# The last stage of a graph kernel, two tiles of nodes at a time: pairs in the transpose, the eviction, the product and the residual addition

## The chip, the cores and the metric

The program runs on one core of a Trainium2 chip. The metric is the device time of one execution in microseconds (us), taken as the median of several runs. The core has five engines with queues of their own: TensorE (PE; its weight loads are listed apart as PEld), VectorE (DVE), ScalarE (ACT), GpSimd (POOL) and SyncE (SP), which here only starts transfers. They wait for each other by semaphores.

## The reference, cut to what matters

Two graph layers over 50,000 nodes with 256 features, each followed by a residual addition and a layer norm. The change touches only the end of the second one:

```
x = h @ Wc
msg = x[row] * norm[:, None]
out = segment_sum(msg, col, num_segments=N) + bc
...
x = _layernorm(x + out)
```

`row` and `col` hold the edges and one loop from each node to itself. Because the sum over edges is linear, the kernel sums first and multiplies by `Wc` afterwards: per node, its own row times a factor, plus the summed rows of its edges, then the product with `Wc`, plus `bc`, plus the node's row, then the layer norm.

## The kernel before

The program runs in stages with a barrier between them. The last one begins near 2870 us of the trace and handles 98 blocks of four tiles; a tile is 128 nodes (one per partition) by 256 features, so there are 392 tiles. Its buffers hold four blocks (`SL = 4`), and its loops are unrolled by 16 tiles (`U = 16`). Per tile:

- SyncE loads the block's node rows into `xin` (shown as x1in); GpSimd gathers the summed edge rows into `gin` by four indirect transfers a block, after ScalarE has refilled that slot with a template (`refill`, L1630) and VectorE has copied the indices (`indices`, L1668).
- VectorE makes `mix` = node row times factor plus edge sum (`mix_rows`, L1677).
- TensorE transposes `mix` in two 128x128 halves into bank 0 or 1 (`transpose`, L1613). Each is one matrix record in the trace.
- ScalarE evicts the two halves into `rt` (`evacuate`, L1644).
- TensorE multiplies both halves by `wc` into one of banks 2 to 5 (`project`, L1621). Both products are fp32, and each shows as two records, so there are four a tile. A last product of three rows, the bias as three bf16 parts times ones, adds `bc` to the 256 columns (L1623).
- VectorE adds the node row into `y` (`add_residual`, L1685), takes statistics (`stats`, L1689; `aggregate`, L1695), and once a block the reciprocal of the deviation (`scale`, L1701; the root is ScalarE's `std`, L1651) and the shift (`shifts`, L1707).
- ScalarE writes the normalised tile into `xo` (`finish`, L1658), and SyncE stores the block.

The order on each engine is written out by `pipeline`: at each turn an engine takes the listed steps, each for the tile `lag` turns back. TensorE does the transposes of tile g and then the product of tile g-2; VectorE does the mix of a tile and then the addition of the tile four behind it (lags 12 and 16), its statistics at lag 17, the aggregation at 18.

The bias parts `bc_parts` are made in an earlier stage, near 796 us, and put into place by three small transfers of SyncE (L751).

Of the kernel before, what the change touches and what calls it, by code (L numbers as in the profile page):

```python
# [8 lines left out]
BF16 = mybir.dt.bfloat16  # L9
# [5 lines left out]
P = 128  # L15
N = 50000
E = 25000
D = 256
# [47 lines left out]
def wait_reuse(eng, sem, count):  # L66

    if not isinstance(count, int) or count > 0:
        eng.wait_ge(sem, count)
# [17 lines left out]
def build(nc, x, edge_index_cols, edge_dst_cols, edge_next_cols, dst_runs, edge_attr_t,  # L87
# [12 lines left out]
    with ctx:  # L100
        def sb(name, shape, dt=FP32, stack=ctx):
            return stack.enter_context(nc.sbuf_tensor(name, shape, dt))
# [23 lines left out]
        wc = sb("wc", [P, A, D])  # L126
        bgat = sb("bgat", [P, D + 1])
        out_bias = sb("out_bias", [P, D])
        bc_parts = sb("bc_parts", [3, D], BF16)
        ones3 = sb("ones3", [3, P], BF16)  # L130
        v_diff = sb("v_diff", [P, A, 4 * H], FP32R)
        v_dst = sb("v_dst", [P, A, 4 * H], FP32R)
# [555 lines left out]
        with s_ph as ph:  # L688
# [42 lines left out]
            with nc.Block() as block:  # L731
                @block.sync
                def _(sp):
                    hold(sp, s_zeroed, 2, sp_gate)
                    sp.dma_start(s_self[0:SP_ROWS, :], scores[0:H, :].rearrange("h (k c) -> (h k) c", k=K)).then_inc(s_score_load, 16)
                    sp.dma_start(s_edge[0:SP_ROWS, :], scores[H:2 * H, :].rearrange("h (k c) -> (h k) c", k=K)).then_inc(s_score_load, 16)
                    sp.dma_start(self_lo[0:SP_ROWS, :], scores[2 * H:3 * H, :].rearrange("h (k c) -> (h k) c", k=K)).then_inc(s_score_load, 16)
                    sp.dma_start(edge_lo[0:SP_ROWS, :], scores[3 * H:4 * H, :].rearrange("h (k c) -> (h k) c", k=K)).then_inc(s_score_load, 16)
                    sp.dma_start(wpre[:, :], edge_pre.rearrange("o (p c) -> (o p) c", p=P)).then_inc(s_pre_load, 16)
                    for to, of in w_loads:  # L740
                        sp.dma_start(to, of).then_inc(s_wts, 16)
                    sp.dma_start(same_row, same_p[0:K, :]).then_inc(s_same_out, 16)
                    hold(sp, s_sig, 1, sp_gate)
                    sp.dma_start(edge_w, wpre[:, :]).then_inc(s_wstore, 16)
                    hold(sp, s_wstore, 16, sp_gate)
                    hold(sp, s_exp, 2, sp_gate)
                    sp.dma_start(s_edge[SP_ROWS:RP, :], edge_w.rearrange("p c -> (p c)").rearrange("(k c) -> k c", k=K)
                                 ).then_inc(s_wload, 16)
                    hold(sp, s_bc, 1, sp_gate)
                    for i in range(3):  # L750
                        sp.dma_start(bc_parts[i:i + 1, :], bc_16[:, i, :]).then_inc(s_bc_put, 16)  # L751
                    hold(sp, s_bc_put, 48, sp_gate)
                    hold(sp, s_same_out, 16, sp_gate)

                @block.gpsimd
# [802 lines left out]
        with ExitStack() as ph:  # L1558
# [2 lines left out]
            fill = sb("fill_e", [P, TB, ROW], stack=ph)  # L1561
            gin = sb("gin_e", [P, SL, TB, ROW], stack=ph)
            mix = sb("mix", [P, 4, D], stack=ph)
            rt = sb("rt_e", [P, 4, A, P], stack=ph)
            y = sb("y_e", [P, SL, TB, D], stack=ph)
            xo = sb("xo_e", [P, SL, TB, D], stack=ph)
            st = sb("st_e", [P, 4, 6], stack=ph)
# [4 lines left out]
            with nc.Block() as block:  # L1572
                @block.sync
                def _(sp):
                    def load(b, s, q, last):
                        hold(sp, e_y, TB * (b + 1 - SL), sp_gate)
                        sp.dma_start(xin[:, s, :, :], node_rows(x1_tab, b, D, last)).then_inc(e_x[s], 16)

                    def store(b, s, q, last):
                        hold(sp, e_fin, TB * (b + 1), sp_gate)  # L1580
                        if last:

                            hold(sp, e_out[s - 1], 16 * (q + 1), sp_gate)
                        sp.dma_start(node_rows(out, b, D, last), xo[:, s, :, :]).then_inc(e_out[s], 16)
                    blocks(sp, SL, [(0, load), (E_BEHIND, store)])
                    for s in range(SL):
                        hold(sp, e_out[s], 16 * len(range(s, NB, SL)), sp_gate)
# [18 lines left out]

                @block.tensor
                def _(pe):
                    def transpose(g, r, q):
                        pe.wait_ge(e_mix, g + 1)  # L1610
                        wait_reuse(pe, e_rt_sb, g - 1)
                        for a in range(A):
                            last = nc.tensor.transpose(bank[r % 2][:, a * P:(a + 1) * P], mix[:, r % 4, a * P:(a + 1) * P],  # L1613
                                                       ident[:, :])
                        last.then_inc(e_rt, 1)

                    def project(g, r, q):
                        pe.wait_ge(e_rt_sb, g + 1)
                        wait_reuse(pe, e_y, g - 3)
                        for a in range(A):  # L1620
                            nc.tensor.matmul(bank[2 + r % 4][:, 0:D], rt[:, r % 4, a, :], wc[:, a, :], start=a == 0, stop=False)  # L1621

                        last = nc.tensor.matmul(bank[2 + r % 4][:, 0:D], ones3[:, :], bc_parts[:, :], start=False, stop=True)  # L1623
                        last.then_inc(e_o, 1)
                    pipeline(pe, NT, U, 2, [(0, transpose), (2, project)])

                @block.scalar
                def _(act):
                    def refill(s):
                        nc.scalar.activation(gin[:, s, :, :], fill[:, :, :], ACT.Copy).then_inc(e_fill, 1)  # L1630

                    def refill_used(g, r, q):
                        if r % TB == TB - 1:
                            act.wait_ge(e_mix, g + 1)
                            refill(r // TB)

                    act.wait_ge(e_tmpl, 2)
                    for s in range(SL):
                        refill(s)

                    def evacuate(g, r, q):
                        act.wait_ge(e_rt, g + 1)
                        wait_reuse(act, e_o, g - 3)
                        nc.scalar.activation(rt[:, r % 4, :, :], bank[r % 2][:, 0:D].rearrange("p (a e) -> p a e", a=A), ACT.Copy  # L1644
                                             ).then_inc(e_rt_sb, 1)

                    def std(g, r, q):
                        if r % TB == TB - 1:
                            s = r // TB
                            act.wait_ge(e_agg, g + 1)  # L1650
                            nc.scalar.activation(rstd[:, s, :], mv[:, s, :, 1], ACT.Sqrt, bias=eps_col[:, 0:1]).then_inc(e_std, 1)  # L1651

                    def finish(g, r, q):
                        s, t = r // TB, r % TB
                        if t == 0:
                            act.wait_ge(e_shift, SL * q + s + 1)
                            wait_reuse(act, e_out[s], 16 * q)
                        nc.scalar.activation(xo[:, s, t, :], y[:, s, t, :], ACT.Identity, bias=shift[:, s, t:t + 1],  # L1658
                                             scale=rstd[:, s, t:t + 1]).then_inc(e_fin, 1)
                    pipeline(act, NT, U, U, [(0, evacuate), (7, std), (1, refill_used), (13, finish)])  # L1660

                @block.vector
                def _(dve):
# [7 lines left out]
                    def mix_rows(g, r, q):  # L1671
                        s, t = r // TB, r % TB
                        if t == 0:
                            dve.wait_ge(e_rows[s], 16 * TB * (q + 1))
                            dve.wait_ge(e_x[s], 16 * (q + 1))
                        wait_reuse(dve, e_rt, g - 3)
                        nc.vector.scalar_tensor_tensor(mix[:, r % 4, :], xin[:, s, t, :], gin[:, s, t, D:D + 1],  # L1677
                                                       gin[:, s, t, 0:D], ALU.mult, ALU.add).then_inc(e_mix, 1)

                    def add_residual(g, r, q):  # L1680
                        s, t = r // TB, r % TB
                        dve.wait_ge(e_o, g + 1)
                        if t == 0:
                            wait_reuse(dve, e_fin, g + TB - U)
                        nc.vector.tensor_tensor(y[:, s, t, :], xin[:, s, t, :], bank[2 + r % 4][:, 0:D], ALU.add).then_inc(e_y, 1)  # L1685

                    def stats(g, r, q):
                        dve.wait_ge(e_y, g + 1)
                        nc.vector.bn_stats(st[:, r % 4, :], y[:, r // TB, r % TB, :]).then_inc(e_mv, 1)  # L1689

                    def aggregate(g, r, q):
# [11 lines left out]
                    def shifts(g, r, q):  # L1703
                        if r % TB == TB - 1:
# [1 line left out]
                            dve.wait_ge(e_rstd, SL * q + s + 1)  # L1706
                            nc.vector.scalar_tensor_tensor(shift[:, s, :], mv[:, s, :, 0], -1.0, rstd[:, s, :],  # L1707
                                                           ALU.mult, ALU.mult).then_inc(e_shift, 1)
                    pipeline(dve, NT, U, U, [(IDX_AHEAD_E, mix_rows), (IDX_AHEAD_E + 4, add_residual), (IDX_AHEAD_E + 5, stats),
                                             (IDX_AHEAD_E + 6, aggregate), (IDX_AHEAD_E + 8, scale), (IDX_AHEAD_E + 9, shifts),  # L1710
                                             (0, indices)])


# [40 lines left out]
```

## Time and profile before

| | |
|---|---|
| runs shown | 3458.55 us median of 3 (3449.05 to 3458.6) |
| the profiled execution | 3461.0 us, of which 3459.2 us are the span of the trace |
| last stage, first product to last bias product | 2882.4 to 3449.8 us, 567.4 us |
| TensorE busy in that stretch | all of it, at a granted clock of 1.00 |
| VectorE, ScalarE, GpSimd busy there | 498.9, 437.5, 392.6 us |

The first line is what a measurement compares; the trace belongs to the second. Busy time counts an engine's instructions, also where one overlaps the next. Granted clock 1.00 is 2.4 GHz, 0.5 is 1.2 GHz.

### The profile page before, as it was taken

What the parts mean: (1) busy time and instruction counts of PE and PEld (TensorE: products, weight loads), DVE (VectorE), ACT (ScalarE), POOL (GpSimd) and SP (SyncE); (2) the same over time, 40 slices, a digit from 0 to 9 for tenths busy, and PEclk for the clock granted to TensorE, in tenths of its full rate; (3) what the DMA queues carried; (4) which work ended last, traced back from release to release, by engine and by line L of the source; (5) the groups of instructions that cost most, each with busy time, mean ns of one, the idle gap of its engine ahead of it and who ended that gap; (6) DMA issues with size and microseconds to landing.
All of it is one profiled execution on the core that took longest, in us unless ns stands there. A gap on an engine that the chain in (4) does not pass through costs nothing. (4 is left out here: it accounts for less than half of the span.)

```text
span 3459.2 us, 70049 instructions
## 1 busy us (share of the span) xinstructions
PE 3010.9 (87%) x16813; PEld 2414.8 (70%) x16813; DVE 2559.4 (74%) x6439; ACT 1810.1 (52%) x4341; POOL 1933.8 (56%) x1896
## 2 busy tenths in 40 slices
PE   6999999952999999999999938888874557999998
PEld 5777777731888888888888837777764555666665
DVE  5666666657677777777777739999994556888887
ACT  3777777741233223323323316666664555777777
POOL 6555555512255555555555554555547776777774
PEclk7999999975999999999999969999996778999999
DMA  6777777740022222222222128888877885777776
GB/s 215 264 267 275 271 270 268 267 134 30 26 66 66 58 66 67 58 66 66 57 66 67 51 92 298 303 295 293 295 256 196 229 231 178 217 218 217 220 217 195
DMA packets 264737, 604.55 MB, mean 175 GB/s; under 512 B 41097, under 2 KB 136850, under 8 KB 264550
## 3 DMA queue, kind: packets, MB, share of 16 engines
q1 hardware_dynamic: 198526, 464.76, 39.8%
q0 software_dynamic: 65856, 139.12, 14.6%
q8 instruction: 22, 0.36, 0.0%
q14 instruction: 37, 0.30, 0.0%
q10 hardware_dynamic: 296, 0.00, 0.0%
HBM read 409.45 MB, written 237.08 MB: 187 GB/s over the span
## 5 line engine op out<-in xcount | busy, mean ns | idle before, releaser
L1082 DVE SCALAR_TENSOR_TENSOR acc<-bank,beta_cols_sb,acc 128x256 f32<-128x256 f32 x1176 | 510.0, 478 | 327.2 <-PE bank L1148 310.9
L1146 PE MATMUL bank<-w_hi,hi 128*128 128x512 f32 x1568 | 615.1, 392 | 12.2 <-POOL lo L997 12.2
L1148 PE MATMUL bank<-w_hi,lo 128*128 128x512 f32 x1568 | 611.4, 390 | 0.0
L1147 PE MATMUL bank<-w_lo,hi 128*128 128x512 f32 x1568 | 611.0, 390 | 0.0
L1047 ACT ACTIVATE acc<-bank,beta_cols_sb 128x256 f32<-128x256 f32 x392 | 164.7, 473 | 656.3 <-PE bank L1148 646.9
L1600 POOL DMA_INDIRECT gin_e<-gcn_tab,lidx_e x392 | 399.7, 1020 | 160.7 <-issue 138.6
L1026 POOL DMA_INDIRECT node_tab<-grow,put_idx x196 | 195.8, 999 | 442.4 <-DVE put_idx L1126 388.8
L1621 PE MATMUL bank<-wc,rt_e 128*128 128x256 f32 x1568 | 404.9, 381 | 0.0
L1146 PEld LDWEIGHTS bank<-w_hi,hi 128*128 128x128 f32 x1568 | 295.0, 188 | 72.0 <-issue 12.4
L1148 PEld LDWEIGHTS bank<-w_hi,lo 128*128 128x128 f32 x1568 | 294.8, 188 | 61.3
L1147 PEld LDWEIGHTS bank<-w_lo,hi 128*128 128x128 f32 x1568 | 295.2, 188 | 59.6
L1316 PE MATMUL bank<-cwo_hi,rt_hi 128*128 128x256 f32 x784 | 245.4, 313 | 95.3 <-DVE rt_lo L1368 89.3
L279 POOL DMA_INDIRECT xs<-in_x,idx x196 | 197.4, 1007 | 214.8 <-issue 211.2
L1359 ACT ACTIVATE xo<-y,shift,rstd 128x256 f32<-128x256 f32 x392 | 221.8, 591 | 162.1 <-DVE shift L1408 162.1
L443 DVE TENSOR_TENSOR xn_lo<-bank,xn_hi 128x512 fp32r<-128x512 f32 x196 | 133.9, 683 | 203.2 <-ACT xn_hi L600 203.2
L1621 PEld LDWEIGHTS bank<-wc,rt_e 128*128 128x128 f32 x1568 | 268.3, 191 | 20.6
L531 PE MATMUL bank<-m_hi,xn_hi 128*128 128x258 f32 x784 | 240.6, 307 | 16.2 <-DVE nrow L453 16.1
L1282 POOL TENSOR_TENSOR xb<-xin,out_bias 128x1024 f32<-128x1024 f32 x98 | 233.4, 2381 | 22.9 <-issue 5.4
L1316 PEld LDWEIGHTS bank<-cwo_hi,rt_hi 128*128 128x128 f32 x784 | 153.5, 196 | 132.6 <-issue 132.4
L279 POOL DMA_INDIRECT xd<-in_x,idx x196 | 202.7, 1034 | 64.5 <-issue 52.6
L1444 POOL DMA_INDIRECT xr<-x_tab,idx_d x196 | 195.7, 999 | 73.9 <-issue 57.9
L1658 ACT ACTIVATE xo_e<-y_e,shift_e,rstd_e 128x256 f32<-128x256 f32 x392 | 230.3, 590 | 0.5 <-DVE shift_e L1707 0.5
(244 smaller groups left out, 7769.8 us busy)
## 6 DMA issues: line engine op xcount, KB each, us to landing
node_tab<-nrow SPq DMA_DIRECT2D x98, 520.0 KB, 3.8
rin<-node_tab SPq DMA_DIRECT2D x98, 520.0 KB, 5.4
x_tab<-xo SPq DMA_DIRECT2D x98, 520.0 KB, 3.4
xn<-in_x SPq DMA_DIRECT2D x98, 512.0 KB, 3.7
xin<-in_x SPq DMA_DIRECT2D x98, 512.0 KB, 6.2
x1in<-x_tab SPq DMA_DIRECT2D x98, 512.0 KB
out_x<-xo_e SPq DMA_DIRECT2D x98, 512.0 KB, 2.8
gcn_tab<-trow SPq DMA_DIRECT2D x49, 520.0 KB, 5.0
```

The source lines that it names most:

```text
L279: nc.gpsimd.indirect_dma_start(out=rows[:, s, t, :], out_offset=None, in_=x[:, :], in_offset=bass.IndirectOffsetOnAxis(ap=idx[:, s, c:c + ...
L531: nc.tensor.matmul(to, xn_hi[:, i % 2, k, a, :], m1_hi[:, a, :], start=a == 0, stop=False)
L1082: nc.vector.scalar_tensor_tensor(acc[:, t % 2, h, :], bank[n][:, h * D:(h + 1) * D], beta_cols_sb[:, 2 * n + h, bass.ds(u, 1)], acc[:, t % ...
L1146: nc.tensor.matmul(bank[n][:, :], hi[:, s, a, e], w_hi[:, a, w], start=a == 0, stop=False)
L1147: nc.tensor.matmul(bank[n][:, :], hi[:, s, a, e], w_lo[:, a, w], start=False, stop=False)
L1148: last = nc.tensor.matmul(bank[n][:, :], lo[:, s, a, e], w_hi[:, a, w], start=False, stop=a == A - 1)
L1282: nc.gpsimd.tensor_tensor(xb[:, s, :, :], xin[:, s, :, :], out_bias[:, :].unsqueeze(1).to_broadcast([P, TB, D]), ALU.add).then_inc(c_xb, 1)
L1316: nc.tensor.matmul(to, rt_hi[:, r % RT, a, :], cwo_hi[:, a, :], start=a == 0, stop=False)
L1359: nc.scalar.activation(xo[:, s, t, 0:D], y[:, s, t, :], ACT.Identity, bias=shift[:, s, t:t + 1], scale=rstd2[:, s, t:t + 1]).then_inc(c_fi ...
L1600: nc.gpsimd.indirect_dma_start(out=gin[:, s, t, :], out_offset=None, in_=gcn_tab[:, :], in_offset=bass.IndirectOffsetOnAxis(ap=lidx[:, s, ...
L1621: nc.tensor.matmul(bank[2 + r % 4][:, 0:D], rt[:, r % 4, a, :], wc[:, a, :], start=a == 0, stop=False)
L1658: nc.scalar.activation(xo[:, s, t, :], y[:, s, t, :], ACT.Identity, bias=shift[:, s, t:t + 1], scale=rstd[:, s, t:t + 1]).then_inc(e_fin, 1)
```

## The change

Transpose, eviction, product and addition now work on pairs of tiles. Four transposes fill one bank of 512 columns; one ScalarE instruction evicts it; one bias product of 512 columns opens the output bank (`bc_parts` holds the bias twice, side by side, so that SyncE starts six small transfers instead of three); the eight `wc` records of two tiles follow; one VectorE addition of 512 columns closes the pair. `mix` and the statistics stay per tile. `rt` has eight slots instead of four, and several lags grow by one turn: the statistics from 17 to 18, the aggregation to 19, `scale` to 21, `shifts` to 22, `std` to 8, `finish` to 14.

```diff
-                    pipeline(pe, NT, U, 2, [(0, transpose), (2, project)])
+                    def transpose_pair(g, r, q):
+                        if r % 2 == 1:
+                            pe.wait_ge(e_mix, g + 1)
+                            wait_reuse(pe, e_rt_sb, PU * q + r // 2 - 1)
+                            for k in range(2):
+                                for a in range(A):
+                                    last = nc.tensor.transpose(bank[r // 2 % 2][:, k * D + a * P:k * D + (a + 1) * P],
+                                                               mix[:, (r - 1) % 4 + k, a * P:(a + 1) * P], ident[:, :])
+                            last.then_inc(e_rt, 1)
+
+                    def project_pair(g, r, q):
+                        if r % 2 == 1:
+                            pe.wait_ge(e_rt_sb, PU * q + r // 2 + 1)
+                            wait_reuse(pe, e_y, PU * q + r // 2 - 3)
+                            to = bank[2 + r // 2 % 4]
+                            nc.tensor.matmul(to[:, :], ones3[:, :], bc_parts[:, :, :].rearrange("p k d -> p (k d)"),
+                                             start=True, stop=False)
+                            for k in range(2):
+                                for a in range(A):
+                                    last = nc.tensor.matmul(to[:, k * D:(k + 1) * D], rt[:, (r - 1) % 8 + k, a, :], wc[:, a, :],
+                                                            start=False, stop=k == 1 and a == A - 1)
+                            last.then_inc(e_o, 1)
+                    pipeline(pe, NT, U, 2, [(0, transpose_pair), (2, project_pair)])
...
                     def evacuate(g, r, q):
-                        act.wait_ge(e_rt, g + 1)
-                        wait_reuse(act, e_o, g - 3)
-                        nc.scalar.activation(rt[:, r % 4, :, :], bank[r % 2][:, 0:D].rearrange("p (a e) -> p a e", a=A), ACT.Copy
-                                             ).then_inc(e_rt_sb, 1)
+                        if r % 2 == 1:
+                            act.wait_ge(e_rt, PU * q + r // 2 + 1)
+                            wait_reuse(act, e_o, PU * q + r // 2 - 3)
+                            nc.scalar.activation(of_pair(rt, r, 8), bank[r // 2 % 2][:, :], ACT.Copy).then_inc(e_rt_sb, 1)
...
                     def add_residual(g, r, q):
-                        s, t = r // TB, r % TB
-                        dve.wait_ge(e_o, g + 1)
...
+                        if r % 2 == 1:
+                            s, t = r // TB, r % TB - 1
+                            dve.wait_ge(e_o, PU * q + r // 2 + 1)
...
+                            nc.vector.tensor_tensor(y[:, s, t:t + 2, :].rearrange("p t d -> p (t d)"),
+                                                    xin[:, s, t:t + 2, :].rearrange("p t d -> p (t d)"),
+                                                    bank[2 + r // 2 % 4][:, :], ALU.add).then_inc(e_y, 1)
...
-                    pipeline(dve, NT, U, U, [(IDX_AHEAD_E, mix_rows), (IDX_AHEAD_E + 4, add_residual), (IDX_AHEAD_E + 5, stats),
-                                             (IDX_AHEAD_E + 6, aggregate), (IDX_AHEAD_E + 8, scale), (IDX_AHEAD_E + 9, shifts),
+                    pipeline(dve, NT, U, U, [(IDX_AHEAD_E, mix_rows), (IDX_AHEAD_E + 4, add_residual), (IDX_AHEAD_E + 6, stats),
+                                             (IDX_AHEAD_E + 7, aggregate), (IDX_AHEAD_E + 9, scale), (IDX_AHEAD_E + 10, shifts),
                                              (0, indices)])
```

On TensorE, at the start of the last stage, the program before reads (L1613 transposes, L1621 the `wc` products, L1623 the bias product):

```order
L1613 MATMUL bank<-ident,mix 128x128 x6
L1621 MATMUL bank<-wc,rt_e 128x256 x2
L1623 MATMUL bank<-bc_parts,ones 128x256
L1613 MATMUL bank<-ident,mix 128x128 x2
L1621 MATMUL bank<-wc,rt_e 128x256 x2
```

And of the change (L1616 transposes, L1625 bias, L1629 `wc` products):

```order
L1616 MATMUL bank<-ident,mix 128x128 x8
L1625 MATMUL bank<-bc_parts,ones 128x512
L1629 MATMUL bank<-wc,rt_e 128x256 x4
L1616 MATMUL bank<-ident,mix 128x128 x4
L1625 MATMUL bank<-bc_parts,ones 128x512
```

The bias product has moved from behind the `wc` products of a tile, where a transpose followed it, to ahead of those of a pair, where a `wc` product follows it; there is one where there were two.

On VectorE, inside the unrolled loop of the last stage, from one addition of the program before to the one after next (L1677 mix, L1685 addition, L1701 the reciprocal):

```order
L1685 TENSOR_TENSOR y_e<-x1in,bank 128x256
L1689 BN_STATS st_e<-y_e 128x6
L1695 BN_AGGR mv_e<-st_e 128x2
L1677 SCALAR_TENSOR_TENSOR mix<-x1in,gin_e 128x256
L1685 TENSOR_TENSOR y_e<-x1in,bank 128x256
L1689 BN_STATS st_e<-y_e 128x6
L1695 BN_AGGR mv_e<-st_e 128x2
L1701 RECIPROCAL rstd_e<-rstd_e 128x4
L1677 SCALAR_TENSOR_TENSOR mix<-x1in,gin_e 128x256
L1685 TENSOR_TENSOR y_e<-x1in,bank 128x256
```

And of the change, from one addition to the next (L1685 mix, L1694 addition, L1712 the reciprocal, L1675 the copy of indices):

```order
L1694 TENSOR_TENSOR y_e<-x1in,bank 128x512
L1700 BN_STATS st_e<-y_e 128x6
L1706 BN_AGGR mv_e<-st_e 128x2
L1685 SCALAR_TENSOR_TENSOR mix<-x1in,gin_e 128x256
L1700 BN_STATS st_e<-y_e 128x6
L1706 BN_AGGR mv_e<-st_e 128x2
L1712 RECIPROCAL rstd_e<-rstd_e 128x4
L1675 COPY lidx_e<-last_sb 128x4
L1685 SCALAR_TENSOR_TENSOR mix<-x1in,gin_e 128x256
L1694 TENSOR_TENSOR y_e<-x1in,bank 128x512
```

Between two additions there stood one mix; now both mixes of a pair stand there, the statistics of two tiles, and in this place the reciprocal and the copy of indices.

## Rows read from the trace of the kernel before

**Rows 1.** The page, part 4: the chain that ended last, by line.
```profile
PE bank L1621 10%; PE bank L1613 4%; PE bank L1623 2%; DMA gin_e<-gcn_tab,lidx_e 0%; ACT xo_e L1658 0%; DVE mix L1677 0%; DVE lidx_e L1668 0%; ACT gin_e L1630 0%; POOL gin_e L1600 0%; DVE st_e L1689 0%; ACTq L1572 0%; DVE y_e L1685 0%; ACT rstd_e L1651 0%; POOLq L1600 0%; DVE mv_e L1695 0%
```

**Rows 2.** Busy time by stretch, last stage; the first row names the columns.
```profile
core 0: us, PE busy (x) PEld busy (x) DVE busy (x) ACT busy (x) POOL busy (x), PEclk, DMA share, GB/s
2882.40:3449.80 567.40, 567.37 (x2740) 369.46 (x2738) 498.89 (x1844) 437.49 (x968) 392.57 (x385) 1.00 0.69 210
```

**Rows 3.** Timeline, TensorE, one tile: start us, duration us, instructions merged (x).
```profile
3303.95 0.28 PE L1623 MATMUL bank<-bc_parts,ones 3*128 3x256 bf16 x1
3304.16 0.44 PE L1613 MATMUL bank<-ident,mix 128*128 128x128 f32 x2
3304.43 1.03 PE L1621 MATMUL bank<-wc,rt_e 128*128 128x256 f32 x4
...
3302.20 0.38 PE L1621 MATMUL bank<-wc,rt_e 128*128 128x256 f32 x1
...
3305.40 0.28 PE L1623 MATMUL bank<-bc_parts,ones 3*128 3x256 bf16 x1
```

**Rows 4.** Timeline, TensorE, the stage's end, where no transpose follows the bias.
```profile
3446.95 0.28 PE L1623 MATMUL bank<-bc_parts,ones 3*128 3x256 bf16 x1
3447.16 0.48 PE L1621 MATMUL bank<-wc,rt_e 128*128 128x256 f32 x1
3447.48 0.59 PE L1621 MATMUL bank<-wc,rt_e 128*128 128x256 f32 x2
```

**Rows 5.** Timeline, TensorE, an earlier stage: a product of 256 columns, then four transposes.
```profile
2121.38 0.28 PE L1318 MATMUL bank<-cwo_hi,rt_lo 128*128 128x256 f32 x1
2121.49 0.60 PE L1305 MATMUL bank<-ident,rin 128*128 128x128 f32 x4
2121.72 0.38 PE L1305 MATMUL bank<-ident,rin 128*128 128x128 f32 x2
```

**Rows 6.** Timeline, VectorE, the last stage.
```profile
3302.87 0.16 DVE L1668 COPY lidx_e<-last_sb 128x4 int32 x1
3302.94 0.48 DVE L1677 SCALAR_TENSOR_TENSOR mix<-x1in,gin_e 128x256 f32<-128x256 f32 x1
3304.09 0.45 DVE L1677 SCALAR_TENSOR_TENSOR mix<-x1in,gin_e 128x256 f32<-128x256 f32 x1
3304.46 0.41 DVE L1685 TENSOR_TENSOR y_e<-x1in,bank 128x256 f32<-128x256 f32 x1
3304.79 0.42 DVE L1689 BATCH_NORM_STATS2 st_e<-y_e 128x6 f32<-128x256 f32 x1
3305.12 0.16 DVE L1695 BATCH_NORM_AGGREGATE mv_e<-st_e 128x2 f32<-128x6 f32 x1
3305.20 0.45 DVE L1677 SCALAR_TENSOR_TENSOR mix<-x1in,gin_e 128x256 f32<-128x256 f32 x1
3305.71 0.42 DVE L1685 TENSOR_TENSOR y_e<-x1in,bank 128x256 f32<-128x256 f32 x1
3306.68 0.18 DVE L1701 RECIPROCAL rstd_e<-rstd_e 128x4 f32<-128x4 f32 x1
3306.85 0.48 DVE L1677 SCALAR_TENSOR_TENSOR mix<-x1in,gin_e 128x256 f32<-128x256 f32 x1
```

**Rows 7.** Two lines, 512 columns from a bank: ns min/median/max, first and last start.
```profile
L443 DVE TENSOR_TENSOR xn_lo<-bank,xn_hi x196: 668/690/693, 42.1 to 730.3; 128x512 fp32r<-128x512 f32 x196
L1497 ACT ACTIVATE trow<-bank x98: 572/577/598, 2619.2 to 2866.0; 128x512 f32<-128x512 f32 x98
```

**Rows 8.** Waits from 2800 to 3430 us: waited for; us in total, times, longest.
```profile
DVE mix L1677 <- issue: 10.5, 21, 0.5
```

**Rows 9.** Timeline, GpSimd, the stage before: one gather of many back to back.
```profile
2700.59 0.99 POOL L1444 DMA_INDIRECT xr<-x_tab,idx_d  x1 [0.30 <-issue]
```

**Rows 10.** Timeline, SyncE's queue around 800 us.
```profile
795.99 1.89 SPq L751 DMA_DIRECT2D bc_parts<-bc  x3
850.63 0.82 SPq L977 DMA_DIRECT2D dt<-diff_t  x2
```

More of the change, by code:

```diff
@@ L128, in build @@
         out_bias = sb("out_bias", [P, D])
-        bc_parts = sb("bc_parts", [3, D], BF16)
+        bc_parts = sb("bc_parts", [3, 2, D], BF16)
         ones3 = sb("ones3", [3, P], BF16)
@@ L750, in _ @@
                     for i in range(3):
-                        sp.dma_start(bc_parts[i:i + 1, :], bc_16[:, i, :]).then_inc(s_bc_put, 16)
-                    hold(sp, s_bc_put, 48, sp_gate)
+                        for half in range(2):
+                            sp.dma_start(bc_parts[i:i + 1, half, :], bc_16[:, i, :]).then_inc(s_bc_put, 16)
+                    hold(sp, s_bc_put, 96, sp_gate)
                     hold(sp, s_same_out, 16, sp_gate)
@@ L1563, in build @@
             mix = sb("mix", [P, 4, D], stack=ph)
-            rt = sb("rt_e", [P, 4, A, P], stack=ph)
+            rt = sb("rt_e", [P, 8, A, P], stack=ph)
             y = sb("y_e", [P, SL, TB, D], stack=ph)
@@ L1575, in load @@
                     def load(b, s, q, last):
-                        hold(sp, e_y, TB * (b + 1 - SL), sp_gate)
+                        hold(sp, e_y, 2 * (b + 1 - SL), sp_gate)
                         sp.dma_start(xin[:, s, :, :], node_rows(x1_tab, b, D, last)).then_inc(e_x[s], 16)
@@ L1608, in _ @@
                 def _(pe):
[L1609 to L1624, printed above, removed]
@@ L1659, in finish @@
                                              scale=rstd[:, s, t:t + 1]).then_inc(e_fin, 1)
-                    pipeline(act, NT, U, U, [(0, evacuate), (7, std), (1, refill_used), (13, finish)])
+                    pipeline(act, NT, U, U, [(0, evacuate), (8, std), (1, refill_used), (14, finish)])
                 @block.vector
@@ L1675, in mix_rows @@
                             dve.wait_ge(e_x[s], 16 * (q + 1))
-                        wait_reuse(dve, e_rt, g - 3)
+                        if r % 2 == 0:
+                            wait_reuse(dve, e_rt, PU * q + r // 2 - 1)
                         nc.vector.scalar_tensor_tensor(mix[:, r % 4, :], xin[:, s, t, :], gin[:, s, t, D:D + 1],
@@ L1680, in add_residual @@
                     def add_residual(g, r, q):
-                        s, t = r // TB, r % TB
-                        dve.wait_ge(e_o, g + 1)
-                        if t == 0:
-                            wait_reuse(dve, e_fin, g + TB - U)
-                        nc.vector.tensor_tensor(y[:, s, t, :], xin[:, s, t, :], bank[2 + r % 4][:, 0:D], ALU.add).then_inc(e_y, 1)
+                        if r % 2 == 1:
+                            s, t = r // TB, r % TB - 1
+                            dve.wait_ge(e_o, PU * q + r // 2 + 1)
+                            if t == 0:
+                                wait_reuse(dve, e_fin, g - 1 + TB - U)
+                            nc.vector.tensor_tensor(y[:, s, t:t + 2, :].rearrange("p t d -> p (t d)"),
+                                                    xin[:, s, t:t + 2, :].rearrange("p t d -> p (t d)"),
+                                                    bank[2 + r // 2 % 4][:, :], ALU.add).then_inc(e_y, 1)
                     def stats(g, r, q):
-                        dve.wait_ge(e_y, g + 1)
+                        dve.wait_ge(e_y, PU * q + r // 2 + 1)
                         nc.vector.bn_stats(st[:, r % 4, :], y[:, r // TB, r % TB, :]).then_inc(e_mv, 1)
```

## The prediction

> **What bounds the kernel now.** I read the chain that ended last first. In the last stage it runs through three lines and all of them are TensorE's: products, transposes, bias [rows 1]. The busy time by stretch says the same: from the first product at 2882.4 us to the last bias at 3449.8 TensorE is busy for 567.37 of 567.40 us at a granted clock of 1.00, so at the upper level, 2.4 GHz [rows 2]. VectorE is next with 498.89 us (88%), ScalarE has 77%, GpSimd 69%, the DMA engines 69%. So the stage lasts as long as TensorE's sequence of instructions: 567.4/392 = 1.45 us a tile, 2.90 a pair, 5.80 a block of four. No other stage is touched but for three small transfers.
>
> The timeline of one tile gives the pieces, start to start [rows 3]: bias to first transpose 0.21, the two transposes 0.27, then four product records 0.217 apart ((1.03 - 0.38)/3, the four merged and one alone), and from the fourth to the bias 0.32. Sum 0.21 + 0.27 + 0.65 + 0.32 = 1.45. The reader is to see that the bias product costs far more than its columns. A product of 256 columns in one pass takes 0.11 until the next start in an earlier stage, and so does each of four transposes behind it (the third starts 0.23 after the first) [rows 5]; here the step into the bias takes 0.32 instead of 0.217 (0.10 more), the step out of it 0.21 instead of 0.11 (0.10 more), and the two transposes behind it 0.27 instead of 0.22. That is 0.25 us of surcharge a tile for going from fp32 to the three-row bf16 product and back.
>
> **The change, part by part.** I call the transposes of a pair T1 to T4 and its product records P1 to P8.
>
> *TensorE.* Per pair the columns stay the same; what changes is how often the surcharge is paid, and what follows the bias.
> - T1 to T4: 3 x 0.11 = 0.33 [rows 5].
> - T4 to bias: 0.11 and the surcharge of 0.10 that a product pays before the bias [rows 3]; 0.21. No row shows this step. Without the surcharge it is 0.11, which would give 196 x 0.10 = 20 us more; with double surcharge it is 0.31. I take 0.21, since what the bias waits for is the fp32 work ahead of it, which is there either way.
> - Bias to P1: 0.21 [rows 4] and 256 more columns, 0.11 [rows 5]; 0.32.
> - P1 to P2: 0.32 (3447.48 - 3447.16); the first product behind a bias lasts 0.48 instead of 0.38 [rows 4].
> - P2 to P8 and P8 to the next T1: 7 x 0.217 = 1.52. Here a transpose follows a product directly. In the earlier stage that step shows no surcharge (2121.38 to 2121.49, and transposes 0.11 apart behind it) [rows 5]; the other end is the 0.05 that transposes behind a bias lose.
>
> Sum 2.70 us a pair against 2.90, both rounded alike. If TensorE stays the only bound: 196 x 0.20 = 39 us.
>
> Beside this stands a rule that speaks against the gain. The Trainium skill, TensorE: Matmul & The Clock Gate, section Back-to-back issue gap, puts an isolated warm matmul at N/2.4 + 2.5 ns. By it two bias products of 256 columns cost 2 x 109 ns and one of 512 costs 216, so merging would save 2 ns a pair, 0.4 us in all. The rows here disagree: the bias takes a tile 0.36 us more than its absence would.
>
> *VectorE, the look-ahead.* Before, TensorE needed a mix two tiles after the addition that stands ahead of it in VectorE's queue; VectorE had 2 x 1.45 us for the work of one tile. Now let E be the end of P8 of pair m. At E the addition of pair m may start; behind it stand, in order, statistics, aggregation, a mix, statistics, aggregation and the second mix of pair m+3. T1 of pair m+3 waits for that mix, and comes one pair period later. TensorE reaches that T1 at E - 0.16 (P8 lasts 0.38, T1 of pair m+2 follows its start by 0.22) + 2.70 = E + 2.54.
>
> The chain, each step the distance to the next start [rows 6]: from the end of a bias product (3305.40 + 0.28) to the addition 0.03 [rows 3, 6]; the addition of 512 columns 0.60; statistics 0.33; aggregation 0.08; mix 0.37; statistics 0.33; aggregation 0.08; the last mix, whole, 0.47 and 0.03 to TensorE. The 0.60 is the 0.69 of a 512-column addition from a bank [rows 7] less the 0.09 by which the next instruction overlaps (0.42 - 0.33); its bounds are 0.60 (0.33 and 0.27 for 256 more columns) and two old additions, 0.66. In a pair with the shift, counted like the copy of indices (0.07), the chain is 2.39; in a pair with reciprocal (0.17, 3306.68 to 3306.85) and copy it is 2.56.
>
> A T1 that finds its mix late can't have its weights loaded ahead, 0.06 more. So the first kind is ready at E + 2.45, in time. The second is ready at E + 2.62, 0.08 late, once a block. I count the block at 2 x 2.70 + 0.08 = 5.48 us instead of 5.80: 98 x 0.32 = 31.4 us.
>
> VectorE's loop branch costs 0.5 us each time round, 21 such waits [rows 8]. Now an aggregation stands ahead of the branch, not the reciprocal that waits for ScalarE; the sequencer is let go when the addition starts, and 0.60 + 0.33 of work covers the 0.5. I count nothing; without that cover 24 rounds cost 12 us.
>
> *The others.* ScalarE does the same columns in half the evictions, so at most its 437 us of now [rows 2], 81% of the shorter stage; its eviction is needed a whole pair later. The reciprocal's root comes behind that eviction: T4, which lasts 0.27 (0.38 for two less 0.11 [rows 5]), ends at E - 0.16 + 0.33 + 0.27 = E + 0.44, the eviction takes 0.58 [rows 7], which leaves 0.8 us for a root of four columns before VectorE asks for it at E + 1.82. GpSimd's gathers can stand 0.99 + 0.30 apart [rows 9], 5.2 us a block, below 5.48; they would bind only if TensorE fell under that, so they cap the gain at 98 x 0.6 = 59 us. DMA share goes from 0.69 to about 0.73. The three added transfers lie behind three that take 1.89 us, and the queue's next work comes at 850.63, 50 us later [rows 10]: hidden; if not, 2 us.
>
> *The ends.* The first T1 waits for a second mix (0.37); at the end the last addition is longer by 0.27 and a second statistics and aggregation stand behind it (0.41): 1.1 us lost.
>
> Sum: 31.4 - 1.1 = 30.3 us less. In the trace's own frame that is 3461.0 - 30.3 = 3430.7 us. The profiled execution is 2.5 us above the median of the runs, 3458.55; there it is 3428 us.
>
> **The rivals.**
> - *TensorE alone sets the pace* and VectorE is never late (chain of the second kind under 2.48): 39 - 1.1 = 38 us less, 3420. For it: the copy after the reciprocal may follow faster than the mix does now. Against it: 0.17 is what stands in the row.
> - *VectorE is late in every pair*, by waits of its sequencer or the branch. When late, two pairs take the chain + 0.06 + 2.86 (T1 to the end of P8: 2.70 - 0.22 + 0.38). With chains 0.2 longer (mean 2.68) a block takes 5.60: 19.6 - 1.1, 3440. The uncovered branch (12 us) gives the same.
> - *The surcharge goes with the columns*, so that one product of 512 pays what two of 256 paid: nothing is saved, 3459. The rule of the Trainium skill above comes to the same time by another way. Against it: the two steps of 0.10 are at the bias's edges, and nothing in the rows grows with columns.
> - *Slower*: the look-ahead decides. The block breaks even where the mean chain reaches 5.80 - 2.92 = 2.88 us, 0.40 above mine. If VectorE's sequencer, which now stands at the addition until P8 ends, paid the 0.5 of [rows 8] in every pair, the mean is 2.98, the block 5.90, and the time 9.8 + 1.1 = 11 us longer, 3469. Against it: before, the 0.5 shows 21 times, not behind each waited addition (3305.71 follows its bias by 0.03).
>
> **How the numbers follow.** About 0.3%, 10 us, is what can be told from no change. Forecast (3428, its own range 3423 to 3433) 0.42; TensorE alone 0.23; late in every pair 0.17; nothing saved 0.08; slower 0.10. The first three are faster by more than 10 us, 0.82, less 0.02 for the upper tail of the third: 0.80 faster, 0.10 within, 0.10 slower. The range takes in the first three and half of the missing surcharge at T4: 3412 to 3448; what is left out is 0.18.
>
> **What would show it.** In the profile after: T4 to bias 0.21, bias to P1 0.32, P1 to P2 0.32, products 0.217 apart, T1 0.22 behind P8 in one pair and about 0.3 in the other; a pair 2.70 to 2.78 us; a stretch of some 537 us instead of 567.4; VectorE idle before most additions; TensorE waiting for the mix once a block, hardly elsewhere. I am wrong if T4 to bias costs 0.11 or 0.31, if TensorE waits for mixes in every pair, or if GpSimd's gathers stand back to back with the mixes waiting for them.

## The result, and the profile after

| | before | changed |
|---|---|---|
| median of 5 runs, us | 3456.12 (3449.05 to 3458.6) | 3420.39 (3416.86 to 3428.46) |
| ratio, 95% interval | | 0.9901 (0.9885 to 0.9916) |
| profiled execution, us | 3461.0 | 3416.86 |
| last stage, start of first to start of last `wc` record | 2882.4 to 3449.2 | 2873.7 to 3404.6 |
| that is, a pair of tiles | 566.8/196 = 2.892 | 530.9/196 = 2.709 |

The changed kernel is 35.7 us faster by the medians, 35.9 us in the last stage of the two traces. The two profiled executions lie 44 us apart, but 8.7 us of that are ahead of the last stage, where only three small transfers were added; runs of one kernel spread that far (3449.05 to 3458.6 before).

The chain that ended last, by line (part 4 of the page of the changed kernel), is still TensorE's, as in [rows 1]:

```profile
PE bank L1629 11%; PE bank L1616 3%; PE bank L1625 2%; DMA gin_e<-gcn_tab,lidx_e 0%; ACT xo_e L1665 0%; ACT gin_e L1637 0%; POOL gin_e L1601 0%; DVE st_e L1700 0%; POOL fill_e L1593 0%; DVE mix L1685 0%; ACTq L1573 0%; ACT rstd_e L1658 0%; DVE mv_e L1706 0%; POOLq L1601 0%; POOL fill_e L1595 0%
```

The busy times of its last stage have the columns of [rows 2]. TensorE is busy throughout at granted clock 1.00, and GpSimd, which issues the same gathers in less time, has gone from 69% to 76%.

```profile
2873.70:3404.90 531.20, 531.20 (x2540) 385.85 (x2539) 461.35 (x1646) 413.40 (x772) 402.57 (x384) 1.00 0.72 224
```

The timeline of TensorE, changed kernel, three pairs (L1616 transposes, L1625 bias, L1629 products); it answers [rows 3 to 5]:

```profile
3201.74 0.60 PE L1629 MATMUL bank<-wc,rt_e 128*128 128x256 f32 x2
3202.21 0.66 PE L1616 MATMUL bank<-ident,mix 128*128 128x128 f32 x4
3202.80 0.39 PE L1625 MATMUL bank<-bc_parts,ones 3*128 3x512 bf16 x1
3203.12 2.00 PE L1629 MATMUL bank<-wc,rt_e 128*128 128x256 f32 x8
3204.95 0.60 PE L1616 MATMUL bank<-ident,mix 128*128 128x128 f32 x4
3205.48 0.38 PE L1625 MATMUL bank<-bc_parts,ones 3*128 3x512 bf16 x1
3205.79 2.00 PE L1629 MATMUL bank<-wc,rt_e 128*128 128x256 f32 x8
```

In the second pair nothing is late. T1 comes 0.21 behind the start of P8 (3203.12 + 2.00 - 0.38 = 3204.74), the bias 0.53 behind T1 (three transposes at 0.11 and the step of 0.20), P1 0.31 behind the bias. From bias to bias this pair takes 2.68 us. The pair before it is the late kind: T1 comes 0.25 behind P8 (3201.74 + 0.60 - 0.38 = 3201.96), and the four transposes last 0.66 instead of 0.60, because the first had no weights loaded ahead.

The waits of the changed kernel from 2890 to 3380 us (waited for; us in total, times, longest us):

```profile
POOL gin_e L1601 <- issue: 110.7, 363, 0.3
ACT rt_e L1652 <- PE bank L1616: 100.7, 91, 1.4
DVE y_e L1694 <- PE bank L1629: 61.0, 181, 0.4
...
PEld bank L1616 <- DVE mix L1685: 24.6, 110, 0.3
```

VectorE waits for TensorE before every addition, some 0.34 us, and TensorE's weight loads wait for a mix 110 times in some 181 pairs. The first row is GpSimd's: it idles 0.3 us between gathers and for nothing else; in this stretch no wait for a refill or an index is left, and no mix waits for gathered rows. One line of the page gives the length of a gather, now 1048 ns on average:

```profile
L1601 POOL DMA_INDIRECT gin_e<-gcn_tab,lidx_e x392 | 410.6, 1048 | 121.1 <-issue 118.3
```

So the gathers stand back to back at 1.35 us, 5.4 a block, beside TensorE's 2 x 2.709 = 5.42.

### The profile page after: what moved, and what is told of

Same layout as the page of the kernel before. It is cut to its first block and busy times, and to the rows that moved or that the text cites. A ratio compares the mean times of both kernels' runs of the same rounds, so it can differ in the third digit from the quotient of the medians.

```text
span 3415.1 us, 68802 instructions
## 1 busy us (share of the span) xinstructions
PE 2966.6 (87%) x16617; PEld 2421.0 (71%) x16617; DVE 2518.5 (74%) x6243; ACT 1785.8 (52%) x4145; POOL 1943.0 (57%) x1896
## 5 line engine op out<-in xcount | busy, mean ns | idle before, releaser
L1601 POOL DMA_INDIRECT gin_e<-gcn_tab,lidx_e x392 | 410.6, 1048 | 121.1 <-issue 118.3
L1629 PE MATMUL bank<-wc,rt_e 128*128 128x256 f32 x1568 | 392.4, 394 | 0.0
L1629 PEld LDWEIGHTS bank<-wc,rt_e 128*128 128x128 f32 x1568 | 283.4, 191 | 75.0 <-issue 44.6
L1006 POOL DMA_INDIRECT trows<-node_tab,get_idx x196 | 200.4, 1022 | 53.8 <-issue 52.7
```

What stands on the lines that cost most here:

```text
L1006: nc.gpsimd.indirect_dma_start(out=trows[:, s, t, :], out_offset=None, in_=node_tab[:, :], in_offset=bass.IndirectOffsetOnAxis(ap=get_idx[ ...
L1601: nc.gpsimd.indirect_dma_start(out=gin[:, s, t, :], out_offset=None, in_=gcn_tab[:, :], in_offset=bass.IndirectOffsetOnAxis(ap=lidx[:, s, ...
L1629: last = nc.tensor.matmul(to[:, k * D:(k + 1) * D], rt[:, (r - 1) % 8 + k, a, :], wc[:, a, :], start=False, stop=k == 1 and a == A - 1)
```

## The experiments

The theory: each bias product costs its columns and a surcharge for its edges, so one in place of two saves 0.20 us a pair; the late mix takes some 0.04 back. Rivals: the pairs as such save (half the evictions, additions, semaphores); the 0.04 is not VectorE's; the gathers already set the pace.

| kernel | median us | ratio to before, 95% interval | first to last product, us | a pair, us |
|---|---|---|---|---|
| changed | 3420.39 | 0.9901 (0.9885 to 0.9916) | 530.9 | 2.709 |
| two bias products a pair | 3474.95 | 1.0050 (1.0032 to 1.0068) | 584.3 | 2.981 |
| two additions a pair | 3424.78 | 0.9916 (0.9899 to 0.9932) | 536.4 | 2.737 |
| later lags | 3417.07 | 0.9894 (0.9878 to 0.9911) | 527.0 | 2.689 |
| no bias product | 3420.73 | 0.9903 (0.9887 to 0.9920) | 527.5 | 2.691 |
| one gather a block | 3415.84 | 0.9883 (0.9859 to 0.9906) | 530.6 | 2.707 |
| one gather, no bias | 3371.53, one run | | 481.5 | 2.457 |
| bias ahead of the transposes, later lags | 3419.70 | 0.9887 (0.9870 to 0.9903) | 525.7 | 2.682 |
| bias of 32 rows | 3426.80, one run | | 530.9 | 2.709 |
| bias of 64 rows | 3424.31, one run | | 531.5 | 2.712 |
| bias of 128 rows | 3413.89, one run | | 524.9 | 2.678 |
| bias of 128 rows, later lags | 3409.81 | 0.9876 (0.9845 to 0.9907) | 522.3 | 2.665 |
| before, bias of 128 rows | 3408.88 | 0.9870 (0.9843 to 0.9897) | 524.2 | 2.674 |

Each ratio is to runs of the kernel before that were taken beside it; their medians lie between 3454.57 and 3458.75 us. The last two columns are from the one profiled execution of each kernel; they leave out what varies ahead of the last stage, and small differences are read there. How far such a reading repeats can be judged by the kernels with 3, 32 and 64 rows and by that with one gather, which are alike on TensorE: 530.6 to 531.5 us.

**Two bias products a pair.**

```diff
-nc.tensor.matmul(to[:, :], ones3[:, :], bc_parts[:, :, :].rearrange("p k d -> p (k d)"), start=True, stop=False)
 for k in range(2):
+    nc.tensor.matmul(to[:, k * D:(k + 1) * D], ones3[:, :], bc_parts[:, k, :], start=True, stop=False)
     for a in range(A):
...
```

> Two bias products of 256 columns a pair, each ahead of its own tile's products; all else as in the changed kernel. My theory (each bias product pays its surcharge, whatever its columns): the second bias adds 0.10 ahead of it, 0.21 for itself and 0.10 at the first product behind it, the first loses 0.11 for its 256 columns: pair 2.68 + 0.30 = 2.98 us, no late mix, some 52 us slower than the changed kernel: 3472 us, slower than before. Rival (the gain came from half the evictions, additions and semaphores): pair stays near 2.72, 3421 us.

Measured 2.981 us a pair and 3474.95 us, slower than before, as my theory had it. TensorE's timeline:

```profile
3199.86 1.13 PE L1628 MATMUL bank<-wc,rt_e 128*128 128x256 f32 x4
3200.92 0.28 PE L1626 MATMUL bank<-bc_parts,ones 3*128 3x256 bf16 x1
3201.13 1.13 PE L1628 MATMUL bank<-wc,rt_e 128*128 128x256 f32 x4
3202.09 0.60 PE L1616 MATMUL bank<-ident,mix 128*128 128x128 f32 x4
```

Four products last 1.13 here, 1.03 in [rows 3]: the 0.10 at the first product behind a bias. The step into the second bias is 0.31 (3199.86 + 1.13 - 0.38 = 3200.61 to 3200.92), out of it 0.21. With all else in pairs, the halved number of bias products is the whole gain, and more: pairs with two of them are worse than single tiles, since a product behind a bias loses 0.10 and a transpose 0.05.

**Two additions a pair.**

```diff
-nc.vector.tensor_tensor(y[:, s, t:t + 2, :]..., xin[:, s, t:t + 2, :]..., bank[2 + r // 2 % 4][:, :], ALU.add).then_inc(e_y, 1)
+for k in range(2):
+    last = nc.vector.tensor_tensor(y[:, s, t + k, :], xin[:, s, t + k, :], bank[2 + r // 2 % 4][:, k * D:(k + 1) * D], ALU.add)
+last.then_inc(e_y, 1)
```

> Two additions of 256 columns in place of the one of 512, at the same place of VectorE's queue. My theory (TensorE waits for a mix that stands behind the addition): the chain grows by 0.06 us; where a mix is late already, two pairs share it, so 0.03 to 0.06 more a pair: pair 2.75 to 2.78, 3426 to 3433 us. Rival (the 0.04 us a pair above TensorE's own 2.68 are not VectorE's): no change, 3420 us.

Measured 2.737 a pair and 3424.78 us, both just under the stated ranges. The pair is 0.028 longer than in the changed kernel, the low end of 0.03 to 0.06: the additions take 0.67 us until the next start instead of 0.60 or 0.61, and about half of that comes out on TensorE, as a wait would that one chain shares between two pairs. TensorE's waits for the mix grow from 24.6 to 32.6 us between 2890 and 3380 us. The runs of the two kernels overlap; the stage, 5.5 us longer, carries the finding.

**Later lags.**

```diff
-(IDX_AHEAD_E + 4, add_residual), (IDX_AHEAD_E + 6, stats), (IDX_AHEAD_E + 7, aggregate), (IDX_AHEAD_E + 9, scale), (IDX_AHEAD_E + 10, shifts)
+(IDX_AHEAD_E + 6, add_residual), (IDX_AHEAD_E + 8, stats), (IDX_AHEAD_E + 9, aggregate), (IDX_AHEAD_E + 11, scale), (IDX_AHEAD_E + 12, shifts)
-(8, std), (1, refill_used), (14, finish)
+(10, std), (1, refill_used), (16, finish)
```

> Addition, statistics, aggregation, scale, shifts, std and finish each two turns later, so that both mixes of the next pair stand ahead of an addition. My theory: no transpose waits for a mix, pair 2.68 us, 7 us less than the changed kernel: 3413 us. Rivals: the wait is for something else, 3420 us; or the buffers, now held two tiles longer, make the node rows late, then slower than 3420 us with VectorE waiting for transfers.

The waits of this kernel from 2890 to 3390 us:

```profile
DVE mix L1685 <- DMA gin_e<-gcn_tab,lidx_e: 11.8, 13, 1.7
...
PEld bank L1616 <- DVE mix L1685: 1.2, 2, 0.9
```

TensorE's wait for the mix is gone (2 times instead of 110), so it was VectorE's chain. The pair is 2.689 instead of 2.68, and the time 3417.07 us instead of 3413. A new wait shows, 13 times of a mix for gathered rows (not node rows, as the rival had it); that it makes up the 0.009 is not shown.

**No bias product.**

```diff
-nc.tensor.matmul(to[:, :], ones3[:, :], bc_parts[:, :, :].rearrange("p k d -> p (k d)"), start=True, stop=False)
...
```

> The bias product is left out, so bc is missing from the output. My theory: TensorE's pair falls by 0.51 (0.10 into the bias, 0.31 for it, 0.10 at the product behind it) to 2.17; VectorE's look-ahead alone would allow (2.45 + 2.92 - 0.51)/2 = 2.43; GpSimd's gathers, 1.30 us each, allow 2.60 and bind: pair 2.61 us, gathers back to back, 21 us less than the changed kernel: 3399 us. Rival (GpSimd follows and does not bind): pair 2.43, 3364 us. Rival (the bias costs only its 512 columns, 0.21): pair 2.50 or more, TensorE still without idle time.

Neither my number nor the rivals': 2.691 a pair, 3420.73 us. A product that costs TensorE 0.5 us a pair was taken away, and the time stayed. Its waits from 2890 to 3390 us:

```profile
POOL gin_e L1601 <- issue: 111.5, 366, 0.3
...
PEld bank L1616 <- DVE mix L1683: 103.3, 151, 2.2
PE bank L1616 <- DVE mix L1683: 72.4, 93, 1.8
DVE mix L1683 <- DMA gin_e<-gcn_tab,lidx_e: 36.6, 53, 1.4
```

TensorE waits for mixes, and mixes for gathered rows. The mechanism I named holds, the gathers bind, but at 2 x 1.35 us and not 2 x 1.30.

**One gather a block, with and without the bias.**

```diff
-for t in range(TB):
+for t in range(1):
     nc.gpsimd.indirect_dma_start(...)
```

(and the waits on `e_rows` count one gather.) In the second kernel the bias product is left out as well.

> The changed kernel with one gather a block instead of four: three tiles in four miss their edge sums in the output. My theory (TensorE and VectorE's chain set the changed kernel's pace): the pair stays at 2.71 us, 3420 us. Rival (the gathers, back to back in the changed kernel at 5.42 us a block, already set it): the pair falls to 2.68 or less and GpSimd idles.

> No bias product and one gather a block (bias and three tiles' edge sums missing in the output). If the gathers alone held the run without the bias at 2.70 us a pair, the pair falls to what VectorE allows, 2.45 to 2.50 us, with VectorE hardly idle: 3420 less 41 to 51 us, about 3374. If something else held it, it stays near 2.70, 3420 us.

The changed kernel's pair doesn't move (2.707), though GpSimd now idles 402 us, waiting for refills (waits from 2890 to 3380 us):

```profile
POOL gin_e L1601 <- ACT gin_e L1637: 402.5, 91, 4.9
```

So the gathers, back to back as they stood, did not set the changed kernel's pace; they stood just below it. Without the bias too the pair falls to 2.457, in the range that VectorE was to allow (one run, 3371.53 us). That the gathers held the kernel without the bias at 2.69 is shown by this.

**The bias ahead of the transposes, with the later lags.**

```diff
+def bias_pair(g, r, q):
+    if r % 2 == 1:
+        wait_reuse(pe, e_y, PU * q + r // 2 - 3)
+        nc.tensor.matmul(bank[2 + r // 2 % 4][:, :], ones3[:, :], bc_parts[:, :, :].rearrange("p k d -> p (k d)"), start=True, stop=False)
...
-pipeline(pe, NT, U, 2, [(0, transpose_pair), (2, project_pair)])
+pipeline(pe, NT, U, 2, [(2, bias_pair), (0, transpose_pair), (2, project_pair)])
```

> The later lags of ahead2, and on TensorE the bias product of a pair ahead of the next pair's transposes instead of between these and the products. From rows: product to bias 0.31, bias to first transpose 0.32, first to second transpose 0.165, fourth transpose to product 0.11, first to second product 0.22: TensorE's own pair 2.63 us instead of 2.68. If GpSimd's gathers bind at about 5.38 us a block, as the run without the bias suggests, the pair stays at 2.69 and the time within 2 us of ahead2's 3417. Rival (TensorE still binds): pair 2.63, 3407 us.

```profile
3199.99 0.39 PE L1623 MATMUL bank<-bc_parts,ones 3*128 3x512 bf16 x1
3200.31 0.66 PE L1616 MATMUL bank<-ident,mix 128*128 128x128 f32 x4
3200.80 1.89 PE L1632 MATMUL bank<-wc,rt_e 128*128 128x256 f32 x8
3202.62 0.39 PE L1623 MATMUL bank<-bc_parts,ones 3*128 3x512 bf16 x1
3203.65 0.65 PE L1616 MATMUL bank<-ident,mix 128*128 128x128 f32 x4 [0.64 <-DVE mix L1688]
```

TensorE's own pair is the 2.63 us that the rows gave (3199.99 to 3202.62), and the next transposes wait for a mix. The mixes in their turn wait for gathered rows (2890 to 3300 us):

```profile
DVE mix L1688 <- DMA gin_e<-gcn_tab,lidx_e: 40.0, 47, 2.4
```

The gathers bind and the pair is 2.682. The time, 3419.70 us, is 2.6 above that of the later lags alone, not within the 2 us that I named; the kernel before was 4 us slower beside these runs too.

**More rows in the bias product.** 32, 64 and 128 rows instead of 3; the added rows of the bias parts are zero, so the output is the same.

```diff
-bc_parts = sb("bc_parts", [3, 2, D], BF16)
-ones3 = sb("ones3", [3, P], BF16)
+bc_parts = sb("bc_parts", [P, 2, D], BF16)
+ones3 = sb("ones3", [P, P], BF16)
...
 nc.gpsimd.memset(ones3[:, :], 1.0).then_inc(s_const, 1)
+nc.gpsimd.memset(bc_parts[:, :, :], 0.0).then_inc(s_const, 1)
...
```

> The changed kernel with the bias product over 128 rows in place of 3 (rows 3 to 127 of the bias parts are zero). If the surcharge comes from the three-row weights: fourth transpose to bias 0.11, bias to first product 0.22, first to second product 0.22, pair no longer TensorE's. If it comes from the step between fp32 and bf16 (my theory): 0.205, 0.315 and 0.32 as before, same time, about 3420 us.

> The changed kernel with the bias product over 32 rows (rows 3 to 31 zero). If any weights that leave part of the array's rows out pay the surcharge: 0.205, 0.315 and 0.32 us as with three rows. If three rows alone do: 0.11, 0.22 and 0.22.

> The changed kernel with the bias product over 64 rows (rows 3 to 63 zero). If any product over part of the rows pays the surcharge: 0.205, 0.315 and 0.32 us, stage 533 us, as with 3 and 32 rows. If half the rows are enough: 0.11, 0.22 and 0.22 us and a stage near 527 us, as with 128.

My theory for the surcharge falls. TensorE with 128 rows:

```profile
3204.66 0.60 PE L1617 MATMUL bank<-ident,mix 128*128 128x128 f32 x4
3205.09 0.38 PE L1626 MATMUL bank<-bc_parts,ones 128*128 128x512 bf16 x1
3205.31 0.38 PE L1630 MATMUL bank<-wc,rt_e 128*128 128x256 f32 x1
```

and with 64:

```profile
3201.39 0.66 PE L1617 MATMUL bank<-ident,mix 128*128 128x128 f32 x4
3201.98 0.39 PE L1626 MATMUL bank<-bc_parts,ones 64*128 64x512 bf16 x1
3202.30 0.48 PE L1630 MATMUL bank<-wc,rt_e 128*128 128x256 f32 x1
```

With 128 rows the bias starts 0.11 behind the fourth transpose (3204.66 + 0.60 - 0.27 = 3204.99, to 3205.09; 0.10 in these roundings), P1 0.22 behind the bias, and lasts 0.38. The step between fp32 and bf16 is still there and costs nothing. With 64 rows it is 0.20, 0.32 and 0.48, as with 3 and 32 (their stages are 531 us each). The weight loads of the 128-row kernel show what the surcharge was:

```profile
3204.99 0.10 PEld L1626 LDWEIGHTS bank<-bc_parts,ones 128*128 128x128 bf16 x1
```

They start 0.10 ahead of their product (3205.09), beside the transpose before it, and so does the load for P1 0.21 ahead of P1 (3205.31):

```profile
3205.10 0.19 PEld L1630 LDWEIGHTS bank<-wc,rt_e 128*128 128x128 f32 x1
```

In the changed kernel the loads of the bias and of P1 start with their products (3205.48 and 3205.79):

```profile
3205.48 0.09 PEld L1625 LDWEIGHTS bank<-bc_parts,ones 3*128 3x128 bf16 x1 [0.17 <-issue]
3205.79 0.30 PEld L1629 LDWEIGHTS bank<-wc,rt_e 128*128 128x128 f32 x2 [0.23 <-issue]
```

So here weights for part of the rows are not loaded beside the product ahead of them, and neither are those of the product that follows. An earlier stage of the changed kernel shows that it isn't the few rows by themselves. There an fp32 product of three rows makes two records, one behind the other:

```profile
300.75 0.18 PEld L552 LDWEIGHTS bank<-attr,w_sb 3*128 3x128 f32 x1
300.86 0.18 PEld L552 LDWEIGHTS bank<-attr,w_sb 3*128 3x128 f32 x1
...
300.75 0.69 PE L552 MATMUL bank<-attr,w_sb 3*128 3x512 f32 x1
301.29 0.59 PE L552 MATMUL bank<-attr,w_sb 3*128 3x512 f32 x1
```

The first load, behind products of 128 rows, starts with its product; the second starts 0.43 ahead of its own (300.86 to 301.29), beside the running product of three rows. So the load is late where the number of rows changes, from 128 to fewer or back; why it is late there is not shown.

The Trainium skill, TensorE: Matmul & The Clock Gate, section Why this matters for your kernels, says that a single product over 32 rows takes the time of one over 128. The duration listed for the bias product itself agrees (0.39 us with 64 rows, 0.38 with 128); in the stream, 3, 32 and 64 rows take 0.3 us more than 128 all the same, at the edges, and there the measurement decides. The Trainium skill, TensorE: Matmul & The Clock Gate, section Back-to-back issue gap, by whose formula for an isolated matmul 512 columns are estimated at 216 ns, agrees once the rows are full (0.22 us from the bias to P1).

**The kernel before, with 128 rows, and the changed one with 128 rows and the later lags.** The first has the edit above in the kernel before and nothing else.

> The kernel before, tile by tile, with nothing changed but the bias product's rows: 128 instead of 3, the added ones zero. If three-row weights are the whole surcharge: bias to transpose 0.11, transpose to transpose 0.11, product to bias 0.22, TensorE's tile 1.20 us; the gathers then bind at 1.35 us each, the stage takes some 529 us, and the time is that of the changed kernel, 3417 to 3420 us, without a single pair. Rival (the pairs are needed, for VectorE or for the semaphores): stays above 3435 us.

> The changed kernel with the bias product over 128 rows and the later lags of ahead2. TensorE 2.37 us a pair and no mix behind an addition; the gathers bind at 2.69 a pair: 3415 to 3417 us, no better than ahead2 by more than 3 us. Rival (TensorE's edge over ahead2 counts): 3405 us or less.

Measured 3408.88 and 3409.81 us, both lower than I expected: the gathers are shorter here, 1.03 us on average, so that they allow 2.67 a pair and not 2.69 or 2.70, which makes some 5 us. The second lies between my number and the rival's 3405: its stage is 4.7 us shorter than with the later lags alone, where TensorE was still busy for 399.3 of the 400 us from 2900 to 3300, so TensorE's edge did count for something. One size changed in the kernel before, with every tile still by itself, does at least what all the pairs did; the intervals of the two ratios still touch, and its stage is 6.7 us shorter than the changed kernel's. Its TensorE timeline answers [rows 3]:

```profile
3200.64 0.27 PE L1624 MATMUL bank<-bc_parts,ones 128*128 128x256 bf16 x1
3200.75 0.38 PE L1614 MATMUL bank<-ident,mix 128*128 128x128 f32 x2
3200.97 1.03 PE L1622 MATMUL bank<-wc,rt_e 128*128 128x256 f32 x4
3201.84 0.27 PE L1624 MATMUL bank<-bc_parts,ones 128*128 128x256 bf16 x1
```

Bias to bias 1.20 us instead of 1.45. The stage takes 1.34 a tile all the same, and the gathers' line from 2900 to 3300 us says why: 300 gathers, back to back but for 4 us. Below it the mixes' wait for them, from 2890 to 3380 us:

```profile
L1601 POOL DMA_INDIRECT gin_e<-gcn_tab,lidx_e x300 | 309.9, 1033 | 91.4 <-issue 87.5 <-ACT gin_e L1631 4.0
...
DVE mix L1678 <- DMA gin_e<-gcn_tab,lidx_e: 50.0, 56, 2.3
```

These two are the fastest kernels here that leave nothing out. I have no version that gets under the gathers.

## Why the prediction was right, and where it was not

Predicted 3428 us (3412 to 3448), measured 3420.39; 30 us of gain against 36. From the first product to the last, where the ends don't count, 31.4 us were predicted and 35.9 measured: 2.4 us lie in the sum on TensorE, 2.1 in the late mix. The kernel before, whose median fell from 3458.55 to 3456.12 us with two more runs, gives another 2.4 us of the time.

- **The sum on TensorE held to 0.01 in each step.** T4 to bias 0.21 (0.20 measured), bias to P1 0.32 (0.31), eight products with their 0.10 (2.00 from P1 to the end of P8), P8 to T1 without surcharge. The pair is 2.68 us and not 2.70, before it was 2.892 and not 2.90: the two roundings don't cancel, and 196 x 0.012 = 2.4 us of gain was lost in the sum.
- **The late mix was sized well and placed wrong.** I counted 0.08 once a block, 0.04 a pair; measured is 2.709 - 2.68 = 0.03. But it comes in small pieces in more than every second pair (110 waits), since the two chains differ less than I had it. The reciprocal takes 0.06 until the next start, not the 0.17 that I read where a mix with waits of its own stood behind it, and the mix before a statistics up to 0.39, not 0.37. The lines, 3206.96 to 3207.02 and 3203.53 to 3203.92, are from two neighbouring pairs:

```profile
3203.53 0.48 DVE L1685 SCALAR_TENSOR_TENSOR mix<-x1in,gin_e 128x256 f32<-128x256 f32 x1
3203.92 0.42 DVE L1700 BATCH_NORM_STATS2 st_e<-y_e 128x6 f32<-128x256 f32 x1
...
3206.96 0.14 DVE L1712 RECIPROCAL rstd_e<-rstd_e 128x4 f32<-128x4 f32 x1
3207.02 0.14 DVE L1675 COPY lidx_e<-last_sb 128x4 int32 x1
```

- **VectorE's loop branch** was covered, as I had it: the wait of 0.5 us at a mix, 21 times in [rows 8], is not among the waits of the changed kernel.
- **The step that failed in its reason:** "what the bias waits for is the fp32 work ahead of it". With that work as it was and 128 rows in the bias product, the step cost nothing (0.10 to 0.11 instead of 0.20): what costs is the change from 128 rows to fewer and back. The price was right because it was read from a row with the same three rows, not for the reason given; the cause would have pointed elsewhere, to padding, which takes 6.7 us more off the stage without any pair.
- **The step that failed in its size:** gathers of 5.2 us a block, capping the gain at 59 us. They take 5.3 to 5.5 us when they stand back to back in this stage, since their mean length is 1.03 to 1.06 us and not the 0.99 of [rows 9]. It did no harm here, because TensorE stayed just above them; without the bias, where they bound, the expectation was off by 21 us.
- **The rivals.** "TensorE alone" would have been 2.68 a pair; the later lags come near it (2.689). "Late in every pair" came true in part: 110 of some 181 pairs wait, but 0.22 us each and 0.03 us a pair over all, not 0.10. "The surcharge goes with the columns" and "slower" are ruled out by TensorE's rows. The gathers, which I had put aside, stood back to back as in the last sign of being wrong, without the mixes waiting for them: where they bind, a pair takes 2.665 to 2.691 us, 0.02 to 0.04 less than the changed kernel's 2.709.
- **The ends**, 1.1 us, can't be told from the noise ahead of the stage.

## What to carry to other kernels

Where a small product stands between large ones, read the starts around it, not its duration: here 0.25 us of a 1.45 us tile lay at its edges. Before merging such products to pay the edges less often, try padding them to all 128 rows with zeros; it adds no columns, and here it did at least as much as the merge. And ask of every other stream how far below the busiest it stands at the pace it will have then, with its length read from the stage itself and the idle time behind each item (0.3 us a gather here) counted in: GpSimd was busy for only 69% of the stage before.

## What the runs showed of the hardware that I had not expected

- A product over 3, 32 or 64 rows among products over 128 paid about 0.3 us at a granted clock of 1.00 (0.10 into it, 0.10 out of it, and 0.10 at a product or, with 3 rows, 0.05 at a transpose behind it); over 128 rows nothing beyond its columns. It is the change of row count that pays: the second of two three-row records in a row has its weights loaded 0.43 us ahead. Whether the stationary or the moving rows decide stays open, as both had the same number in every run.
- Gathers of 128 rows, each with 0.3 us of idle time behind it, last 1.00 us at the median in the stage before (mean 1.00, longest 1.09) and in this one too, but there some are longer, up to 1.3 us, and the mean is 1.02 to 1.06 us. What lengthens them is not shown.
- TensorE is listed as busy for all 531.20 us of the changed kernel's stage, the 0.10 us that each step into and out of the bias takes beyond its columns included: its busy time told nothing of the surcharge.
